# Transposed attention scores with the row maximum folded into a matmul, in a float32 attention and feed-forward kernel

### What is the reference?

```python
def reference(x, QK, VO, w_gate, w_up, w_down):   # x: 16 x 512 x 128, float32
    xn = layernorm(x)                             # over the 128 features, eps 1e-5, no scale or offset
    xQK = einsum('btd,de->bte', xn, QK)           # QK, VO: 128 x 128
    scores = einsum('bte,bue->btu', xQK, xn) / sqrt(128)
    attn = softmax(scores, axis=2)
    av = einsum('btu,bud->btd', attn, xn)
    s = einsum('btd,de->bte', av, VO)
    gate = einsum('bsd,hd->bsh', xn, w_gate / 127)  # int32 weights, 384 x 128
    up = einsum('bsd,hd->bsh', xn, w_up / 127)
    h = silu(gate) * up
    g = silu(einsum('bsh,dh->bsd', h, w_down / 127))
    return x + s * g
```

### What does the change do?

- Scores are made transposed: keys on the partitions, the 512 queries along the free axis, one bank for each of four key tiles, all four banks held at once. Exponentials of them can go straight into the product with the values, so the 16 transposes of probabilities of a batch are gone.
- The maximum of a query is now over partitions and banks. It is taken of the leading part (hi times hi) alone: one `tensor_reduce` on VectorE over the four banks (128 x 512 results out of 128 x 2048), four TensorE transposes of the result, a second `tensor_reduce` over 128 partitions' worth (128 x 4 out of 128 x 512).
- The negated maxima go by a DMA, in pieces of 4 bytes, into row 0 of `q_lo`. Row 0 of q is free for that: feature 0 is folded into the weights (row 0, and for QK also column 0, subtracted), and feature 0 of xn is set to 1.0. The matmul of `q_lo` then adds minus the maximum, and row 0 of the product with the values gives the row sums, which two small DMAs bring back from `av_hi` and `av_lo`.
- The layernorm is moved from GpSimd to ScalarE (scale and bias), and so is the hi part of the values; GpSimd takes the lo parts of three of four probability tiles.
- The order on every engine is written anew, with the first and last batches written out; 26 transposes of the identity stand before the first batch, and weights are loaded from two queues.

The core of the diff:

```diff
+            def max_row(n, p):
+                sp.wait_ge(minus_max_done, n + 1)
+                sp.wait_ge(q_lo_ready, n + 1)
+                sp.dma_start(q_lo[p][0:1, :].bitcast(F32), minus_max[:, :].bitcast(F32)).then_inc(max_row_loaded, 16)
+
+            def sum_columns(n):
+                sp.wait_ge(av_lo_ready, n + 1)
+                sp.dma_start(sums[:, 0, :], av_hi[0:1, :].bitcast(F32)).then_inc(sums_loaded, 16)
+                sp.dma_start(sums[:, 1, :], av_lo[0:1, :].bitcast(F32)).then_inc(sums_loaded, 16)
...
-            def scores(b, p, i):
-                pe.wait_ge(q_lo_ready, b + 1)
...
-                product(score_ps[i % 2][:, :], [(q_hi[p][:, s], xT_hi[p][:, :]), (q_hi[p][:, s], xT_lo[p][:, :]),
-                                                (q_lo[p][:, s], xT_hi[p][:, :])]).then_inc(scores_done[i], 1)
-
-            def turn_probs(b, i):
...
+            def leading_scores(n, p, k):
+                pe.wait_ge(q_hi_ready, n + 1)
+                if later(n, 1):
+                    pe.wait_ge(probs_lo_ready[0] if k == 0 else exp_done[k], n)
+                nc.tensor.matmul(scores(k), xT_hi[p][:, k * P:(k + 1) * P], q_hi[p][:, :],
+                                 start=True, stop=True).then_inc(leading_done[k], 1)
+
+            def scores_x_rest(n, p, k):
+                pe.wait_ge(max_done, n + 1)
+                nc.tensor.matmul(scores(k), xT_lo[p][:, k * P:(k + 1) * P], q_hi[p][:, :],
+                                 start=False, stop=False, skip_group_check=True)
+
+            def scores_q_rest(n, p, k):
+                pe.wait_ge(max_row_loaded, 16 * (n + 1))
+                nc.tensor.matmul(scores(k), xT_hi[p][:, k * P:(k + 1) * P], q_lo[p][:, :],
+                                 start=False, stop=True, skip_group_check=True).then_inc(scores_done[k], 1)
+
+            def turn_max(n, read=None):
+                pe.wait_ge(max_done, n + 1)
+                bank_is_free(read)
+                for i in range(TILES):
+                    last = nc.tensor.transpose(ffn_ps[:, i * P:(i + 1) * P],
+                                               part_max[:, :].rearrange("u (p i) -> u i p", i=TILES)[:, i, :], ident[:, :])
+                last.then_inc(part_max_turned, 1)
...
             def step(b, pair, p):
+                attend(b, p, 1); up(b + 1, 1 - p, 0); gate(b + 1, 1 - p, 1); attend(b, p, 2)
+                turn_max(b + 1, (scaled_done, b)); attend(b, p, 3, last=True); up(b + 1, 1 - p, 1)
+                down(b, 0, (minus_max_done, b + 2), first=True); gate(b + 1, 1 - p, 2); down(b, 2)
+                down(b, 1, last=True); scores_x_rest(b + 1, 1 - p, 0); turn_x(b + 2, p, (av_lo_ready, b + 1))
+                scores_x_rest(b + 1, 1 - p, 1); scores_q_rest(b + 1, 1 - p, 0); scores_q_rest(b + 1, 1 - p, 1)
+                scores_x_rest(b + 1, 1 - p, 2); scores_x_rest(b + 1, 1 - p, 3); scores_q_rest(b + 1, 1 - p, 2)
+                project_vo(b); project_q(b + 2, p); up(b + 1, 1 - p, 2); scores_q_rest(b + 1, 1 - p, 3)
+                gate(b + 2, p, 0); leading_scores(b + 2, p, 1); leading_scores(b + 2, p, 0)
+                leading_scores(b + 2, p, 2); attend(b + 1, 1 - p, 0, (q_lo_ready, b + 3), first=True)
+                leading_scores(b + 2, p, 3); turn_back(b)
...
+            def exp(n, k):
+                act.wait_ge(scores_done[k], n + 1)
+                if k > 0 and later(n, 1):
+                    act.wait_ge(probs_lo_ready[k], n)
+                s = score_ps[:, k * T:(k + 1) * T]
+                nc.scalar.activation(s if k == 0 else probs[k - 1][:, :], s, ACT.Exp).then_inc(exp_done[k], 1)
...
-            def row_max(b, p, i):
-                dve.wait_ge(scores_done[i], b + 1)
-                nc.vector.tensor_reduce(neg_max[p][:, i:i + 1], score_ps[i % 2][:, :], AX.X, ALU.max,
-                                        negate=True).then_inc(max_done[i], 1)
...
+            def column_max(n):
+
+                for k in range(TILES):
+                    dve.wait_ge(leading_done[k], n + 1)
+                nc.vector.tensor_reduce(part_max[:, :], score_ps[:, :].rearrange("u (k t) -> u t k", k=TILES), AX.X,
+                                        ALU.max).then_inc(max_done, 1)
+
+            def over_rows(n):
+                dve.wait_ge(part_max_turned, n + 1)
+                nc.vector.tensor_reduce(minus_max[:, :], ffn_ps[:, :].rearrange("p (i u) -> p i u", i=TILES), AX.X,
+                                        ALU.max, negate=True).then_inc(minus_max_done, 1)
```

More of the change, by code:

```diff
@@ L82, in gated_attention_kernel @@
         xv_lo = [sb(f"xv_lo{p}", [P, TILES, D], F32R) for p in range(2)]
[L83 to L88, removed]
+        part_max = sb("part_max", [P, T])
+        minus_max = sb("minus_max", [P, TILES], F32R)
+        probs = [sb(f"probs{k}", [P, T]) for k in range(1, TILES)]
+        probs_hi = [sb(f"probs_hi{k}", [P, T], F32R) for k in range(TILES)]
+        probs_lo = [sb(f"probs_lo{k}", [P, T], F32R) for k in range(TILES)]
         av_hi, av_lo = sb("av_hi", [P, T], F32R), sb("av_lo", [P, T], F32R)
+        sums = sb("sums", [P, 2, TILES])
+        row_sum = sb("row_sum", [P, TILES])
+        recip = sb("recip", [P, TILES])
         tanh_g = [sb(f"tanh_g{j}", [P, T]) for j in range(HT)]
@@ L92, in gated_attention_kernel @@
         h = [sb(f"h{j}", [P, T]) for j in range(HT)]
-        h_hi = [[sb(f"h_hi{p}{j}", [P, T], F32R) for j in range(HT)] for p in range(2)]
-        h_lo = [[sb(f"h_lo{p}{j}", [P, T], F32R) for j in range(HT)] for p in range(2)]
+        h_hi = [sb(f"h_hi{j}", [P, T], F32R) for j in range(HT)]
+        h_lo = [sb(f"h_lo{j}", [P, T], F32R) for j in range(HT)]
         tanh_f = sb("tanh_f", [P, T])
@@ L135, in later @@
[L135 to L148, removed]
+        leading_done, max_done, max_row_loaded = sems("leading_done", TILES), sem("max_done"), sem("max_row_loaded")
@@ L162, in _ @@
-            for pair in range(1, 2):
-                for p in range(2):
[L165 to L183, removed]
+            def load(n, p, half):
+                if later(n, 2):
+                    sp.wait_ge(x_loaded[p], 16 * half)
+                sp.dma_start(x_all[:, n, :], x_v[n]).then_inc(x_loaded[p], 16)
@@ new lines, in store, with store_last @@
+            def store(n):
+                sp.wait_ge(final_done, n + 1)
+                sp.dma_start(out_v[n], x_all[:, n, :]).then_inc(out_stored, 16)
+            def store_last(n):
+                for half in range(2):
+                    s = slice(half * TILES // 2 * D, (half + 1) * TILES // 2 * D)
+                    sp.wait_ge(last_done, half + 1)
+                    sp.dma_start(out_v[n, :, s], x_all[:, n, s]).then_inc(out_stored, 16)
+            load(0, 0, 0)
+            sp.dma_start(qk_f[:, :], qk).then_inc(qk_loaded, 16)
@@ new lines, in _, with step @@
+            sp.dma_start(qk_row[:, :], qk[0:1, :].partition_broadcast(P)).then_inc(qk_loaded, 16)
+            load(1, 1, 0)
+            load(2, 0, 1)
+            sp.dma_start(wd_i[:, :], w_down_t.rearrange("(j p) d -> p j d", p=P)).then_inc(wd_loaded, 16)
+            sp.dma_start(vo_f[:, :], vo).then_inc(vo_loaded, 16)
+            sp.dma_start(vo_row[:, :], vo[0:1, :].partition_broadcast(P)).then_inc(vo_loaded, 16)
+            def step(b, pair, p):
+                max_row(b, p); load(b + 5, 1 - p, pair + 2 + p); sum_columns(b - 1); store(b - 2)
@@ new lines, in _ @@
+            load(3, 1, 1); load(4, 0, 2); load(5, 1, 2); max_row(0, 0); max_row(1, 1); load(6, 0, 3); sum_columns(0)
+            max_row(2, 0); load(7, 1, 3); sum_columns(1); store(0); max_row(3, 1); load(8, 0, 4); sum_columns(2)
+            store(1)
+            with sp.Fori(2, 5) as pair:
+                for p in range(2):
+                    step(pair * 2 + p, pair, p)
+            max_row(10, 0); load(15, 1, 7); sum_columns(9); store(8); max_row(11, 1); sum_columns(10); store(9)
+            max_row(12, 0); sum_columns(11); store(10); max_row(13, 1); sum_columns(12); store(11); max_row(14, 0)
@@ L195, in _ @@
                                     base=0, pattern=[[-1, P]], channel_multiplier=1).then_inc(ident_ready, 1)
+            nc.gpsimd.memset(minus_half[:, :], -0.5).then_inc(const_ready, 1)
+            for p in range(2):
+                nc.gpsimd.memset(xn[p][:, :, 0:1], 1.0).then_inc(ones_ready, 1)
+            pool.wait_ge(const_ready, 3)
             def variance_plus_eps(n, p):
                 pool.wait_ge(aggr_done, n + 1)
+                if later(n, 1):
+                    pool.wait_ge(rstd_done, n)
@@ L217, in xv_hi_part @@
[L217 to L227, removed]
+                if later(n, 2):
+                    pool.wait_ge(xn_ready, n - 1)
@@ new lines, in _ @@
+            variance_plus_eps(5, 1); inverse_deviation(5, 1); h_rest(3, 0); probs_rest(3, 1); probs_rest(3, 2)
+            probs_rest(3, 3); h_rest(3, 2); h_rest(3, 1); add_x(2); xv_rest(4, 0); variance_plus_eps(6, 0)
+            inverse_deviation(6, 0)
```

(174 more changed lines are left out.)

590 lines of the change are left out of this document (269 added, 321 removed).

### Where does the old version spend its time?

The page is one execution under the profiler, slowest core; times in us unless marked ns, Lnnn a source line. Parts: engine busy times, 40 slices in busy tenths (PEclk is TensorE's granted clock), DMA queues, the critical chain, the costliest instruction groups (busy, mean ns, idle before and its releaser), DMA issues.

```text
span 243.1 us, 4070 instructions
## 1 busy us (share of the span) xinstructions
PE 225.0 (93%) x1152; PEld 183.4 (75%) x1152; DVE 210.4 (87%) x458; ACT 183.0 (75%) x418; POOL 165.6 (68%) x166
## 2 busy tenths in 40 slices
PE   0578999999999999999999999999999999999873
PEld 0447788888888888888888888888888888888651
DVE  2568999898989989898989989898999989897832
ACT  2438686978979696987979696987979696997830
POOL 3515594958688695958689595858779595855540
PEclk9999999999999999999999999999999999999996
DMA  6600000000301012010301012010401010011011
GB/s 175 202 0 0 0 4 0 18 29 1 129 0 43 0 50 79 0 43 0 129 0 43 0 46 83 0 43 0 129 0 43 0 43 0 0 46 44 0 43 43
DMA packets 5735, 9.19 MB, mean 38 GB/s; under 512 B 608, under 2 KB 1760, under 8 KB 5728
## 3 DMA queue, kind: packets, MB, share of 16 engines
q1 hardware_dynamic: 5728, 9.11, 11.1%
HBM read 4.92 MB, written 4.19 MB: 37 GB/s over the span
## 4 chain that ended last, share of the span: by engine, by line
PE 90%; DVE 5%; ACT 1%; DMA 1%; issue 1%; POOL 1%; DVEq 0%
PE front_ps L268 23%; PE score_ps L268 18%; PE ffn_ps L268 13%; PE probsT_ps L304 11%; PE gate_ps L268 9%; PE up_ps L268 9%; PE ffn_ps L355 3%; PE front_ps L276 3%; DMA x_all<-in_x 1%; DVE act_g L545 1%; DVE sgT L561 1%; DVE neg_max L539 1%; DVE xT_lo L516 1%; DVE gT L556 1%; DVE h L552 1%
## 5 line engine op out<-in xcount | busy, mean ns | idle before, releaser
L233 POOL TENSOR_TENSOR h_lo<-h,h_hi 128x512 fp32r<-128x512 f32 x48 | 61.2, 1290 | 49.8 <-ACT h_hi L419 49.8
L539 DVE TENSOR_REDUCE neg_max<-score_ps 128x1 f32<-128x512 f32 x64 | 43.4, 681 | 4.2 <-PE score_ps L268 4.2
L434 ACT ACTIVATE probs<-score_ps,neg_max 128x512 f32<-128x512 f32 x64 | 44.4, 707 | 0.0
L534 DVE TENSOR_TENSOR probsT_lo<-probsT_ps,probsT_hi 128x512 fp32r<-128x512 f32 x64 | 43.7, 683 | 0.0
L445 ACT ACTIVATE tanh_g<-gate_ps 128x512 f32<-128x512 f32 x48 | 29.0, 604 | 16.8 <-PE up_ps L268 16.8
L304 PE MATMUL probsT_ps<-ident,probs 128*128 128x128 f32 x256 | 38.3, 273 | 1.4 <-ACT probs L434 1.4
L439 ACT ACTIVATE probsT_hi<-probsT_ps 128x512 fp32r<-128x512 f32 x64 | 38.8, 606 | 0.1
L304 PEld LDWEIGHTS probsT_ps<-ident,probs 128*128 128x128 f32 x256 | 31.2, 141 | 8.4 <-ACT probs L434 2.0
L545 DVE SCALAR_TENSOR_TENSOR act_g<-tanh_g,gate_ps 128x512 f32<-128x512 f32 x48 | 32.8, 684 | 3.5 <-ACT tanh_g L445 3.0
L429 ACT ACTIVATE scaled<-ffn_ps,recip 128x128 f32<-128x128 f32 x60 | 17.1, 370 | 24.4 <-PE ffn_ps L355 24.4
L552 DVE TENSOR_TENSOR h<-up_ps,act_g 128x512 f32<-128x512 f32 x48 | 32.9, 686 | 0.6
(11 more groups left out here) (69 smaller groups left out, 510.3 us busy)
## 6 DMA issues: line engine op xcount, KB each, us to landing
x_all<-in_x SPq DMA_DIRECT2D x16, 256.0 KB, 2.7
out_dram<-x_all SPq DMA_DIRECT2D x15, 256.0 KB, 2.0
out_dram<-x_all SPq DMA_DIRECT2D x2, 128.0 KB, 1.7
wg_i<-in_w_gate_t SPq DMA_DIRECT2D x1, 192.0 KB, 3.1
wu_i<-in_w_up_t SPq DMA_DIRECT2D x1, 192.0 KB, 3.2
wd_i<-in_w_down_t SPq DMA_DIRECT2D x1, 192.0 KB, 3.6
qk_f<-in_qk SPq DMA_DIRECT2D x1, 64.0 KB, 2.4
vo_f<-in_vo SPq DMA_DIRECT2D x1, 64.0 KB, 3.3
```

What stands on the lines that cost most here:

```text
L233: nc.gpsimd.tensor_tensor(h_lo[p][j][:, :], h[j][:, :], h_hi[p][j][:, :].bitcast(F32), ALU.subtract).then_inc(h_lo_ready[j], 1)
L434: nc.scalar.activation(probs[i][:, :], score_ps[i % 2][:, :], ACT.Exp, bias=neg_max[p][:, i:i + 1], accum_out=row_sum[p][:, i:i + 1]).then ...
L534: nc.vector.tensor_tensor(probsT_lo[p][:, :, s], probsT_ps[i % 2][:, :].rearrange("p (k t) -> p k t", k=TILES), probsT_hi[p][:, :, s].bitc ...
L539: nc.vector.tensor_reduce(neg_max[p][:, i:i + 1], score_ps[i % 2][:, :], AX.X, ALU.max, negate=True).then_inc(max_done[i], 1)
```

### How fast was the old version?

| | |
|---|---|
| median of the timed runs | 245.75 us |
| span of the profiled execution | 243.1 us |
| TensorE matmuls (PE) | 225.0 us busy, 93% |
| TensorE weight loads (PEld) | 183.4 us, 75% |
| VectorE (DVE) | 210.4 us, 87% |
| ScalarE (ACT) | 183.0 us, 75% |
| GpSimd (POOL) | 165.6 us, 68% |
| mean granted clock of TensorE | 0.992 |
| chain that ended last | PE 90%, DVE 5%, ACT 1% |

### Faster or slower?

| | before | after |
|---|---|---|
| median of 4 timed runs | 245.82 us | 252.3 us |
| range | 245.68 to 246.04 | 252.17 to 253.1 |
| span of the profiled execution | 243.1 us | 250.4 us |

A forecast was written before the change was run, and what follows sets the result against it. The prediction took TensorE to bound the loop, at 13.74 us a batch before. With steps near 12.95 us, 14 steady steps save about 11 us and the ends perhaps 3, giving 231.5 us, range 223.5 to 242.

The forecast's parts named there:

- the forecast range: Whole kernel: predicted to take between 223.5 and 242 us, around 231.5 us.
- TensorE needs 13.74 less three groups of transposes, 12.4 us a batch: TensorE per batch: 48 wide matmuls stay, three transpose groups of about 0.45 us go, 21 us less on 16 batches.
- VectorE about 11.5 us of work a batch, ScalarE about 12.2: Work per batch after the change: VectorE falls from 13.17 us to about 11.5, ScalarE rises from 11.54 to about 12.2.
- A step near 12.95 us from engines that are nearly full: Time per steady batch: with two engines at nearly the whole period, waits were expected to bring it near 12.95 us.
- The only ring summed in the forecast: Chain on the one set of score banks, through the maximum to the last exponential: closes at about 12.1 us, inside the period.
- The strongest way to slower, a DMA of the maxima of over 5 us: DMA queued behind loads and stores: score banks' loop about 14.3 us a batch, kernel 254 us; slower by over 0.2%: 0.11.
- The ends would save 3 us: Rewritten first and last batches, with weights loaded earlier: perhaps 3 us saved beyond the steady steps.

### Why was the prediction wrong?

**The main cause.** The changed kernel took 252.3 us because both parts of q were written to SBUF with a step of 16 bytes (and the hi part read back with it). That makes each of the two instructions 1.10 us long instead of 0.60 (ScalarE) and 0.69 (VectorE), and they follow one another in the ring of waits that sets the time from one batch to the next, the period. With the same values written to the same places in packed order, and PSUM read with the step instead, the kernel took 234.11 us, 4.6% less than the 245.39 us of the kernel before and inside the forecast range. The period went from 14.12 to 12.70 us.

**The second cause, which hangs on the first.** The layernorm's shift, a VectorE product of two SBUF operands of four elements each, took 1.17 us in the steady batches, because it waited for the end of a GpSimd instruction. Made a reduction that reads one operand and leaves out the factor of the inverse deviation, with the q writes left as they were, it took 0.15 us and the kernel 242.48 us. With q packed and the shift untouched it falls into the last 0.2 us of a GpSimd instruction and hardly waits. So the two do not add: 9.8 us for the shift alone, 18.0 for q written packed in its own order, which leaves out the reordering of the queries (234.33 us), 20.1 for both (232.16 us). Only the kernel of 234.11 us leaves out nothing.

**TensorE needs 13.74 less three groups of transposes, 12.4 us a batch: nearly right.** With packed order TensorE was busy for all 12.70 us of a period. Of the 0.3 us more, 0.2 stand at three wide matmuls that start their successors after 0.27 to 0.31 us instead of 0.23 without transposes before them; the rest is the rounding of 0.23 over 48 matmuls.

**VectorE about 11.5 us of work a batch, ScalarE about 12.2: this is the step that failed.** Measured were 12.97 and 12.95 us in 14.10. The step costed each new instruction by the number of its elements and did not look at its access patterns or at which memory its operands lie in. What was left out is 0.5 us for `q_hi`, 0.4 for `q_lo` and 1.0 for the blocked shift; with packed q the two engines had 11.92 and 12.41. (In that kernel the `row_sum` product, 0.15 us when alone, mostly took 0.35 to 0.45, again ending with a GpSimd instruction.) The reduction over four banks, the new instruction that looked the most doubtful, was sized right: 2.2 us forecast, 2.29 measured.

**A step near 12.95 us from engines that are nearly full: wrong in kind.** No engine was full in the slow kernel, TensorE included (13.52 of 14.10 us). The period was the sum of a ring: 6.3 us of TensorE's own order, 1.1 of ScalarE, 6.6 of VectorE and 0.14 of hand-over. The only ring summed in the forecast was that of the score banks. The two rings through `q_hi` and `q_lo`, of 14.1 and 13.4 us, were not looked for, though the kernel's text shows them. In the longer one VectorE's order puts `q_lo` ahead of the reduction, the shift and the `h` for which TensorE waits; in the shorter one the product with the values waits for `q_lo` because it and the product of q use one PSUM bank.

**The strongest way to slower, a DMA of the maxima of over 5 us: right side, wrong reason.** It landed in 1.9 us, and no trace shows TensorE waiting for it. The result was near the 254 us given for that case by chance.

**The ends would save 3 us: wrong.** Outside the 13 steady steps they cost 3.6 more. The first transposes of x start at 8.87 us instead of 7.45, since VectorE waits 2.0 us for the broadcast row of the QK weights, which takes 5.1 us to land, before it computes the first shift. The third batch's q comes 3.1 us later than before, and 1.3 of these go when the shift reads one operand. How the rest is shared was not tried. The 26 transposes put ahead of the first batch bought no faster start: they end at 6.5 us, TensorE then stands for 2.4 us, its granted clock from 9 to 15.6 us was 0.50 (1.2 GHz), and its first wide matmuls start 0.43 us apart, as they did in the kernel before.

**Was the maximum itself dear?** With the reduction cut to one of four banks the kernel took 240.31 us, 12.0 less. But while q is strided the shorter ring stops the period at 13.37 us, so that only 0.75 us count of what was taken out of the longer one (1.6 for the reduction and 1.0 for the shift, which no longer met GpSimd), about 10 us in all; the other 2 come at the ends. The whole chain of the maximum is in the kernels of 234.11 and 232.16 us, where TensorE sets the period. So in the steady batches its instructions are hidden there, apart from TensorE's four transposes. What it costs at the ends no run shows.

**The waits of VectorE behind GpSimd.** The shift ended 0.02 us behind the GpSimd instruction that was under way at its start, in each of the batches where it was held up. The Trainium skill, page SBUF - State Buffer, section Who interferes with whom, states that a VectorE instruction with two SBUF inputs contends with a GpSimd one that reads SBUF, that one with at most one SBUF input, outside the two-port modes, does not, and that the one that issues second is blocked until the other has finished; the traces agree, with 1.17 us against 0.15.

### What carries over to other kernels?

Cost an instruction by the walk it makes through memory, not only by its element count: where the data must be reordered between PSUM and SBUF, walk in the order of the SBUF side and put the step on the PSUM side. Where several engines are nearly full (13.52, 12.97 and 12.95 of 14.10 us here), sum the rings of waits through every bank that is reused and through each engine's fixed order: 0.9 us of strided writes cost 1.4 us a batch here, since they also put the shift behind a GpSimd instruction. Look at each small VectorE instruction with two SBUF operands for a GpSimd instruction that may be under way, and give it one operand, or another engine, where a ring passes through it.

### What did the runs show of the hardware?

- A write of 512 float32 elements a partition to SBUF with a step of 16 bytes took 1.10 us on ScalarE (0.60 packed) and 1.10 on VectorE (0.69 packed, there with one operand also read with that step; how its 0.4 us divides between write and read is not shown). The Trainium skill, page SBUF - State Buffer, section Door 1: The DMA port swizzle, speaks of cachelines of 16 bytes and a penalty for every access that crosses to a new one; the measurement agrees for this step. The same note has 4 fp32 as how far one can stride for free; read as a step of four elements, the measurement contradicts it.
- Reads of PSUM by ScalarE and VectorE with a step of 512 bytes took 0.60 and 0.69 us, as packed ones do; VectorE reads of PSUM with a step of 16 bytes took 0.68 us; and a reduction with a step of a whole bank took 2.29 us for 2048 elements.
- A weight load of 128x128 from `part_max` with a step of 16 bytes took 207 ns, against 145 ns for the packed block of x in the same kernel. No run takes the step away, so that it is the cause is not shown.
- A VectorE instruction of four elements with two SBUF operands, 0.15 us when alone, took up to 1.25 us beside GpSimd, and ended within 0.03 us of the GpSimd instruction under way at its start. Some tenths of a us decide how long it waits: in the changed kernel GpSimd's instruction started 0.13 us ahead of it in the steady batches, with q packed one was 1.1 us old and nearly over.
- A DMA of 2.0 KB in 128 pieces of 16 bytes landed in 1.9 us (median), no later than a store of 256 KB (2.1 us).
